# Moving the up-weight loads of a gate/up loop to SyncE's queue, and a later wait ahead of a scan chain

## The chip, the cores and the metric

The kernel runs on the eight cores of one Trainium2 chip. Each core runs the same program on its own sequence of 4096 rows; the cores exchange nothing. The metric is the device time of the slowest core in microseconds.

## The reference, cut to what matters

One layer: a feed-forward block, an attention-like block made of cumulative sums, and the same feed-forward block again, each on the layer-normed input and added to it.

```python
def _weight_quant(w):                      # three values: -s, 0, s
    scale = 1.0 / jnp.clip(jnp.mean(jnp.abs(w)), 1e-05)
    return jnp.clip(jnp.round(w * scale), -1.0, 1.0) / scale
def _act_quant(x):                         # 8 bits per row
    scale = 127.0 / jnp.clip(jnp.max(jnp.abs(x), axis=-1, keepdims=True), 1e-05)
    return jnp.clip(jnp.round(x * scale), -128.0, 127.0) / scale
def _L0_ffn_ref(x, w_gate, w_up, w_down):  # 1024 -> 4096 -> 1024
    gate = jax.nn.silu(_bitlinear(x, w_gate))
    return _bitlinear(gate * _bitlinear(x, w_up), w_down)
def _L0_attn_ref(x, ...):                  # 1024 -> 1024
    K = jnp.exp(_linear(x, Wk1, bk1))
    S = jnp.cumsum(K * x, axis=1) / (jnp.cumsum(K, axis=1) + 1e-06)
    Q = jax.nn.sigmoid(_linear(x, Wq1, bq1)); O_ar = S * Q
    K2 = sigmoid(0.02 * _linear(shift(x), Wk2, bk2) / 32)
    S2 = jnp.cumsum(K2 * (x - shift(O_ar)), axis=1)
    return _linear(O_ar + S2 * shift(q_act(Q)), Wproj, bproj)
x = x + 0.5 * ffn(ln(x)); x = x + attn(ln(x)); x = x + 0.5 * ffn(ln(x))
```

## The kernel before, in words

**Preparation.** SyncE loads the three feed-forward matrices in 1 MB pieces, VectorE and ScalarE turn them into three-valued bf16 weights, and GpSimd stores these in the HBM scratch tensors sc_g, sc_u and sc_d. This ends at about 500 us.

**Chunks.** The 4096 rows are taken in eight chunks of 512 (loop over c at the end of the file). A chunk lives in SBUF as xsb[c % 2] and goes through a first feed-forward pass, the attention stage and a second feed-forward pass. At a chunk's start SyncE waits (semaphore dO) until the y of the chunk before has been stored, and then issues the 2 MB load of the next chunk's x (L1140). At its end SyncE waits for VectorE and ScalarE and issues the 2 MB store of y (L1155). In chunk 7 there is no next x and so neither that wait nor that load. The second pass of a chunk also prepares the quantized input of the next chunk (pre_next), so that the next first pass can begin right behind its down matmuls.

**A feed-forward pass** (emit_ffn_rest). The gate/up loop has 16 steps k: eight output blocks ob of 512 columns, two halves icg of the contraction. A step runs 32 matmuls of 128x512 (gate L620, up L625) on one half of the arena sarena (halves bs = k % 2, each with 512 KB of gate and 512 KB of up weights). gu_load(k) waits until TensorE is through with that half (gu_arena_cT) and issues the gate load (L567) and the up load (L569), both on ScalarE's queue. gu_load(0) and (1) stand at the head of the pass, gu_load(k + 2) behind step k and, where k closes an output block, behind ScalarE's and VectorE's evacuation of that block (Silu L587, product L590, row maximum L596). Both loads of a step raise one semaphore, dGU[bs], for which TensorE waits ahead of the step. Then the products are scaled (L661), transposed (L421, L424) and rounded to integers (L454, L458), and the down loop runs 16 steps (L702) on loads of sc_d from ScalarE's queue (L683). VectorE adds the result to xsb (L715, L727). The loads of step k are called g and u with k behind them below: g0, u0, g1, u1, g2, u2.

**The attention stage** (emit_attn). The rows are taken in two halves th. emit_half_mms(th) runs the projections K, Q and K2 in that order (L772, weights loaded by GpSimd with aw_load, L752), and ScalarE evacuates each (L788). Both halves' projections are issued ahead of chain(0). chain(th) multiplies and scans on GpSimd (L838), VectorE (L849) and ScalarE, and wproj_mms applies the output projection. Each engine works through its instructions in the order of the program, so GpSimd comes to chain(0) only when it has issued the weight loads of both halves and the first two of the output projection.

Of the kernel before, what the change touches and what calls it, by code (L numbers as in the profile page):

```python
# [40 lines left out]
def build_nc(L=4096, T=512):  # L41
# [103 lines left out]
    dGU = [Sem(st, nc, "dGU0"), Sem(st, nc, "dGU1")]  # L145
# [11 lines left out]
    cS = Sem(st, nc, "cS")  # L157
    cT = Sem(st, nc, "cT")
    cG = Sem(st, nc, "cG")

    V, S, TE, SY, G = nc.vector, nc.scalar, nc.tensor, nc.sync, nc.gpsimd
# [299 lines left out]
    def xstage(tt):  # L461
        hs, ti = tt // 2, tt % 2
        return VT[:, :, hs * 256 + ti * 128:hs * 256 + ti * 128 + 128]
# [82 lines left out]
    def emit_ffn_rest(c, xb, p, pre_next=None, attn_next=None):  # L546
# [8 lines left out]
        gu_arena_cT = [cT.n, cT.n]  # L555
# [3 lines left out]
        def gu_load(k):  # L559
            ob_, icg_ = divmod(k, 2)  # L560
            bs = k % 2
            S.wait_ge(cT.h, gu_arena_cT[bs])
            src_g = bass.AP(sc_g, ob_ * (128 * 8 * 512) + icg_ * 4 * 512,
                            [[8 * 512, 128], [512, 4], [1, 512]])
            src_u = bass.AP(sc_u, ob_ * (128 * 8 * 512) + icg_ * 4 * 512,
                            [[8 * 512, 128], [512, 4], [1, 512]])
            dGU[bs].inc(S.dma_start(  # L567
                out=gsl[:, bs * 2048:(bs + 1) * 2048], in_=src_g), 16)
            dGU[bs].inc(S.dma_start(  # L569
                out=usl[:, bs * 2048:(bs + 1) * 2048], in_=src_u), 16)  # L570

        if c == 0:
            for s_, n_ in tern_done["gu"]:
                s_.wait(S, n_)
        gu_load(0)
        gu_load(1)

        hpart = smal[:, 256:288]
# [24 lines left out]
        for ob in range(8):  # L603
            for icg in range(2):
# [30 lines left out]
                if k + 2 < 16:  # L635
                    gu_load(k + 2)
# [101 lines left out]
    def emit_attn(c, xb, pre01_done=False):  # L738
# [21 lines left out]
        def proj(w_hbm, out_fm, out_off, func, bias_ap, scale, rhs_off, th):  # L760
            aw_load(w_hbm, 0)
            aw_load(w_hbm, 1)
            for dc in range(DC):
                kp = dc // 2
                bsel = kp % 4
                dAW[bsel].wait(TE)
                if dc == 0:
                    TE.wait_ge(cS.h, proj_evac_cS[0])
                    TE.wait_ge(cS.h, proj_evac_cS[1])
                tl_ = None  # L770
                for et in range(DC):
                    tl_ = TE.matmul(  # L772
                        out=pb[et][:, 0:HT],
                        lhsT=aw_tile(dc, et),
                        rhs=xn2T[:, dc, rhs_off + th * HT:
                                 rhs_off + th * HT + HT],
                        start=(dc == 0), stop=(dc == DC - 1))
                cT.inc(tl_)
                if dc % 2 == 1:
                    aw_arena_cT[bsel] = cT.n  # L780
                    if kp + 2 < 4:
                        aw_load(w_hbm, kp + 2)
            for eh in range(2):
                cT.wait(S)
                sl2 = None
                for ei in range(4):
                    et = eh * 4 + ei
                    sl2 = S.activation(  # L788
                        out=out_fm[:, et, out_off + th * HT:
                                   out_off + th * HT + HT],  # L790
                        in_=pb[eh * 4 + ei][:, 0:HT], func=func,
                        bias=bias_ap[:, et:et + 1], scale=scale)
                cS.inc(sl2)
                proj_evac_cS[eh] = cS.n

        def emit_half_mms(th):
            tt0 = th * 2
            transpose_quads(
                [([xstage(tt)[:, dc, :] for dc in range(DC)],
                  xn2T[:, :, 1 + tt * 128:1 + (tt + 1) * 128])  # L800
                 for tt in (tt0, tt0 + 1)])
            transpose_quads(
                [([xb[:, tt, dc * 128:(dc + 1) * 128] for dc in range(DC)],
                  VT[:, :, tt * 128:(tt + 1) * 128])
                 for tt in (tt0, tt0 + 1)])
            if th == 0:
                cV.wait(V)
                V.tensor_copy(out=xn2T[:, :, 0], in_=xnc)
                V.tensor_copy(out=QB[:, :, 0], in_=qc)
                cV.inc(V.tensor_copy(out=OAR[:, :, 0], in_=oarc))  # L810
            cV.wait(TE)
            cS.wait(TE)
            proj(wk1t, KB, 0, AF.Exp, b_k1, 1.0, 1, th)
            half_cS_K[th] = cS.n
            proj(wq1t, QB, 1, AF.Sigmoid, b_q1, 1.0, 1, th)
            proj(wk2t, K2B, 0, AF.Sigmoid, b_k2s, K2SCALE, 0, th)
            half_cS[th] = cS.n
            half_cV[th] = cV.n

        def chain(th):  # L820
# [7 lines left out]
                return (dl, KB[:, dl, o0:o0 + HT], KV[:, dl, o0:o0 + HT],  # L828
                        VT[:, dl, o0:o0 + HT], K2B[:, dl, o0:o0 + HT])

            G.wait_ge(cS.h, half_cS_K[th])
            G.wait_ge(cV.h, cV_pre)
            V.wait_ge(cS.h, half_cS_K[th])
            gkv = {}
            for l in GL:
                dl, KBl, KVl, VTl, K2l = lslices(l)
# [237 lines left out]

        wp_evac_cV = [cV.n, cV.n]
        half_cS = [cS.n, cS.n]
        half_cS_K = [cS.n, cS.n]
        half_cV = [cV.n, cV.n]
        if c == 0:
            for grp in (tern_done["gu"], tern_done["d"]):  # L1080
                for s_, n_ in grp:
                    s_.wait(G, n_)
        emit_half_mms(0)
        attn_pre_tts(xb, (2, 3))
        emit_half_mms(1)
        if DEBUG_ATTN and c == 0:
            cS.wait(SY)
# [11 lines left out]
        aw_load(wpt, 0)  # L1099
        aw_load(wpt, 1)  # L1100
        lanes0 = chain(0)
        wproj_mms(0, lanes0)
        aw_load(wpt, 0)
        aw_load(wpt, 1)
        lanes1 = chain(1)
        if DEBUG_ATTN and c == 0:
            cV.wait(SY)
# [27 lines left out]
    for c in range(NCH):  # L1135
        xb = xsb[c % 2]
        if c + 1 < NCH:
            if c >= 1:
                dO.wait(SY, 16 * c)
            dX[(c + 1) % 2].inc(SY.dma_start(  # L1140
                out=xsb[(c + 1) % 2][:, :, :],
                in_=x_hbm.ap()[(c + 1) * T:(c + 2) * T, :]
                .rearrange("(a p) d -> p a d", p=128)), 16)
        emit_ffn_rest(c, xb, c % 2,
                      attn_next=(lambda: attn_pre_tts(xb, (0, 1))))
        emit_attn(c, xb, pre01_done=True)
        emit_ffn_pre(c, xb, False, c % 2, skip01=True)
        pn = None
        if c + 1 < NCH:
            pn = (lambda cc: (lambda: emit_ffn_pre(cc, xsb[cc % 2], True,  # L1150
                                                   cc % 2)))(c + 1)
        emit_ffn_rest(c, xb, c % 2, pre_next=pn)
        cV.wait(SY)
        cS.wait(SY)
        dO.inc(SY.dma_start(  # L1155
            out=y_hbm.ap()[c * T:(c + 1) * T, :].rearrange("(a p) d -> p a d",
                                                           p=128),
            in_=xb[:, :, :]), 16)
# [29 lines left out]
```

## Time and profile before

| | us |
|---|---|
| median of 2 runs | 6725.0 (6717.08 to 6732.93) |
| the profiled execution, its own time | 6725.45 |
| its span on the slowest core (core 1) | 6724.2 |
| spans of the eight cores | 6644.5 to 6724.2 |
| TensorE busy | 4015.2 (60%) |
| VectorE / ScalarE / GpSimd busy | 2509.6 / 1721.7 / 476.8 |

Rows of the profile give the start and the length in us, the engine, the line of the kernel, the operation, out<-in by the program's names and the count; brackets give the idle time of the engine just before, and what ended it. ACTq, SPq and POOLq are the queues from which ScalarE, SyncE and GpSimd issue DMAs. PE is TensorE, DVE is VectorE, ACT is ScalarE, POOL is GpSimd. A matmul's duration overlaps that of the next one.

### The profile page before, as it was taken

The numbers are of one execution on the slowest core, as the hardware profiler recorded it, in microseconds if no ns is written. First come the engines' busy times: TensorE is split into PE (matmuls) and PEld (weight loads), VectorE is DVE, ScalarE is ACT, GpSimd is POOL, SyncE is SP. The second block draws the span as 40 slices with busy tenths as digits, with TensorE's granted clock in tenths as the row PEclk, the third lists the DMA queues.
The fourth block names the chain that finished last, engine by engine and source line by source line (L and its number), as shares of the span: only waits on it lengthen the run. The fifth ranks groups of instructions, "written<-read, shape, count | busy, mean of one in ns | idle before, by whom it ended". The sixth has DMA issues, their size and how long they took to land.

```text
span 6724.2 us, 56894 instructions; the slowest of 8 cores (6644.5 to 6724.2 us)
## 1 busy us (share of the span) xinstructions
PE 4015.2 (60%) x19026; PEld 2120.0 (32%) x19026; DVE 2509.6 (37%) x4103; ACT 1721.7 (26%) x2272; POOL 476.8 (7%) x505
## 2 busy tenths in 40 slices
PE   0007637675568647576377755686376763687456
PEld 0003414333233323344133332333233441333323
DVE  4543163223542344331642235322532316412442
ACT  4553113122131221231131221313122311312212
POOL 0000020001100020000200021000200012000200
PEclk6558869887779868798688967798688876898778
DMA  7992522425224243235224253143333252242522
GB/s 217 279 279 100 108 55 88 123 89 95 71 65 153 75 76 107 75 105 112 52 82 136 88 83 87 61 146 87 63 100 100 88 113 50 76 132 82 94 82 88
DMA packets 229226, 699.97 MB, mean 104 GB/s; under 512 B 22096, under 2 KB 22096, under 8 KB 224848
## 3 DMA queue, kind: packets, MB, share of 16 engines
q10 hardware_dynamic: 110592, 402.70, 19.2%
q0 software_dynamic: 76576, 159.41, 13.2%
q1 hardware_dynamic: 41776, 134.24, 6.4%
q8 instruction: 161, 2.64, 0.2%
q14 instruction: 121, 0.99, 0.1%
HBM read 788.55 MB, written 41.94 MB: 124 GB/s over the span
## 4 chain that ended last, share of the span: by engine, by line
PE 41%; DVE 21%; DMA 16%; ACT 14%; issue 7%; POOL 1%; DVEq 1%; ACTq 0%; SPq 0%; POOLq 0%
PE PB L620 11%; PE PB L625 11%; PE PB L702 9%; DMA sarena<-sc_d 8%; PE PB L772 5%; PE PB L421 4%; DMA sarena<-sc_u 3%; DVE pool L590 3%; ACT qi L454 2%; ACT poolb L458 2%; ACT pool L661 2%; ACT pool L788 1%; ACT pool L587 1%; DVE smal L596 1%; DMA pool<-wgt 1%
## 5 line engine op out<-in xcount | busy, mean ns | idle before, releaser
L620 PE MATMUL PB<-sarena,poolb 128*128 128x512 bf16 x4096 | 1587.8, 388 | 356.5 <-DMA sarena<-sc_u 250.6
L625 PE MATMUL PB<-sarena,poolb 128*128 128x512 bf16 x4096 | 1586.8, 387 | 0.0
L702 PE MATMUL PB<-sarena,poolb 128*128 128x512 bf16 x4096 | 954.1, 391 | 224.8 <-DMA sarena<-sc_d 224.0
L421 PE MATMUL PB<-ident,pool 128*128 128x128 f32 x2144 | 491.6, 365 | 963.8 <-ACT pool L535 368.0
L590 DVE SCALAR_TENSOR_TENSOR pool<-PB,smal,pool 128x512 f32<-128x512 f32 x512 | 381.9, 746 | 1356.3 <-ACT pool L587 1356.3
L620 PEld LDWEIGHTS PB<-sarena,poolb 128*128 128x128 bf16 x4096 | 407.2, 99 | 926.5 <-issue 487.3
L587 ACT ACTIVATE pool<-PB,smal 128x512 f32<-128x512 f32 x512 | 327.0, 686 | 1436.5 <-PE PB L625 1405.4
L421 PEld LDWEIGHTS PB<-ident,pool 128*128 128x128 f32 x2144 | 375.0, 195 | 1003.4 <-issue 1001.9
L702 PEld LDWEIGHTS PB<-sarena,poolb 128*128 128x128 bf16 x4096 | 397.6, 100 | 777.0 <-issue 371.1
L625 PEld LDWEIGHTS PB<-sarena,poolb 128*128 128x128 bf16 x4096 | 406.8, 99 | 478.8 <-issue 38.9
L772 PE MATMUL PB<-poolb 128*128 128x256 bf16 x3072 | 422.8, 308 | 159.8 <-ACT pool L788 125.4
L715 DVE SCALAR_TENSOR_TENSOR xsb<-PB,smal,xsb 128x512 f32<-128x512 f32 x64 | 43.6, 744 | 1155.1 <-PE PB L702 1155.1
L772 PEld LDWEIGHTS PB<-poolb 128*128 128x128 bf16 x3072 | 332.9, 110 | 249.4 <-issue 175.7
L438 DVE TENSOR_SCALAR qi<-PB,smal 128x512 int32<-128x512 f32 x320 | 240.3, 751 | 434.7 <-PE PB L424 420.0
L596 DVE TENSOR_REDUCE smal<-pool 128x1 f32<-128x512 f32 x512 | 351.2, 686 | 54.0 <-DVE pool L590 1.4
L1049 PE MATMUL PB<-poolb 128*128 128x512 bf16 x512 | 202.4, 574 | 262.2 <-DMA poolb<-wpt 150.2
L752 POOL DMA_DIRECT2D poolb<-wk1t x64 | 45.8, 720 | 4364.5 <-PE PB L702 4273.0
L454 ACT ACTIVATE qi<-PB,smal 128x512 int32<-128x512 f32 x320 | 220.6, 690 | 156.0 <-PE PB L424 136.0
L661 ACT ACTIVATE pool<-pool,smal 128x4096 f32<-128x4096 f32 x64 | 232.2, 3698 | 61.3 <-DVE smal L645 61.3
L1036 PE MATMUL PB<-bprow,onesrb 1*128 1x512 bf16 x64 | 29.8, 615 | 352.1 <-DVE poolb L960 352.1
L458 ACT ACTIVATE poolb<-qi,smal 128x512 bf16<-128x512 int32 x320 | 231.6, 724 | 31.3 <-ACT qi L454 2.2
L424 PE MATMUL PB<-ident,pool 128*128 128x128 f32 x672 | 238.2, 354 | 0.0
(141 smaller groups left out, 3013.5 us busy)
## 6 DMA issues: line engine op xcount, KB each, us to landing
sarena<-sc_g ACTq DMA_DIRECT2D x256, 512.0 KB, 4.3
sarena<-sc_u ACTq DMA_DIRECT2D x256, 512.0 KB, 5.5
sarena<-sc_d ACTq DMA_DIRECT2D x256, 512.0 KB, 3.9
pool<-wgt SPq DMA_DIRECT2D x32, 1024.0 KB, 10.8
pool<-wut SPq DMA_DIRECT2D x32, 1024.0 KB, 11.9
pool<-wdt SPq DMA_DIRECT2D x32, 1024.0 KB, 11.1
poolb<-wk1t POOLq DMA_DIRECT2D x64, 512.0 KB, 7.5
poolb<-wq1t POOLq DMA_DIRECT2D x64, 512.0 KB, 7.9
```

Source lines behind the costliest of these rows:

```text
L421: TE.transpose(out=PB[:, b * 1024 + j * 128: b * 1024 + (j + 1) * 128], in_=s_, identity=ident[:, :])
L438: cV.inc(V.tensor_scalar(out=qiV[:, 0:w_], in0=pt, scalar1=dcol, scalar2=None, op0=ALU.add))
L454: cS.inc(S.activation(out=qiS[:, 0:w_], in_=pt, func=AF.Identity, bias=dcol))
L458: cS.inc(S.add(out=dst, in_=qiS[:, 0:w_], add=nm128_ap))
L587: cS.inc(S.activation(out=sl, in_=pb[ttg * 4 + (tt % 2)][:, :], func=AF.Silu, scale=cg[:, tt:tt + 1]))
L590: cV.inc(V.scalar_tensor_tensor(out=hbuf[:, tt, ob_ * 512:(ob_ + 1) * 512], in0=pb[ttg * 4 + 2 + (tt % 2)][:, :], scalar=cu[:, tt:tt + 1], ...
L596: cV.inc(V.reduce_max(out=hpart[:, tt * 8 + ob_:tt * 8 + ob_ + 1], in_=hbuf[:, tt, ob_ * 512:(ob_ + 1) * 512], axis=AXX, apply_absolute_va ...
L620: TE.matmul(out=pb[ttg * 4 + (tt % 2)][:, :], lhsT=aq[:, tt, ic, :], rhs=gsl[:, bsel * 2048 + ic4 * 512: bsel * 2048 + (ic4 + 1) * 512], s ...
L625: tl_ = TE.matmul(out=pb[ttg * 4 + 2 + (tt % 2)][:, :], lhsT=aq[:, tt, ic, :], rhs=usl[:, bsel * 2048 + ic4 * 512: bsel * 2048 + (ic4 + 1) ...
L661: cS.inc(S.activation(out=hbuf[:, tt, :], in_=hbuf[:, tt, :], func=AF.Identity, scale=s2v[:, tt:tt + 1]))
L702: tl_ = TE.matmul(out=pb[tt * 2 + obk][:, :], lhsT=hq[:, tt, ic, :], rhs=dsl[:, bsel * 2048 + ic2 * 1024 + obk * 512: bsel * 2048 + ic2 * ...
L772: tl_ = TE.matmul(out=pb[et][:, 0:HT], lhsT=aw_tile(dc, et), rhs=xn2T[:, dc, rhs_off + th * HT: rhs_off + th * HT + HT], start=(dc == 0), ...
```

## The change

Two edits. First, the up load of each step is issued from SyncE's queue, behind a wait of its own for TensorE; the gate load stays on ScalarE's. Second, the start of chain(th) waits until ScalarE has evacuated K2, the last of the three projections, where it waited for K, the first.

```diff
@@ gu_load
             dGU[bs].inc(S.dma_start(
                 out=gsl[:, bs * 2048:(bs + 1) * 2048], in_=src_g), 16)
-            dGU[bs].inc(S.dma_start(
+            SY.wait_ge(cT.h, gu_arena_cT[bs])
+            dGU[bs].inc(SY.dma_start(
                 out=usl[:, bs * 2048:(bs + 1) * 2048], in_=src_u), 16)
@@ emit_half_mms
             proj(wk1t, KB, 0, AF.Exp, b_k1, 1.0, 1, th)
-            half_cS_K[th] = cS.n
             proj(wq1t, QB, 1, AF.Sigmoid, b_q1, 1.0, 1, th)
             proj(wk2t, K2B, 0, AF.Sigmoid, b_k2s, K2SCALE, 0, th)
             half_cS[th] = cS.n
@@ chain
-            G.wait_ge(cS.h, half_cS_K[th])
+            G.wait_ge(cS.h, half_cS[th])
             G.wait_ge(cV.h, cV_pre)
-            V.wait_ge(cS.h, half_cS_K[th])
+            V.wait_ge(cS.h, half_cS[th])
```

## Rows read from the trace of the kernel before

**Rows 1.** Waits, all engines: engine line waited for: us in total, times, longest us.
```profile
PE PB L620 <- DMA sarena<-sc_u: 250.6, 25, 102.7
```

**Rows 2.** Timeline of the end of chunk 1 and the start of chunk 2.
```profile
2065.66 0.33 ACTq L567 DMA_DIRECT2D sarena<-sc_g  x1
2066.01 0.45 ACTq L569 DMA_DIRECT2D sarena<-sc_u  x1
2066.55 0.39 ACTq L567 DMA_DIRECT2D sarena<-sc_g  x1
...
2071.38 0.38 SPq L1155 DMA_DIRECT2D y<-xsb  x1
...
2074.47 0.59 PE L620 MATMUL PB<-sarena,poolb 128*128 128x512 bf16 x1 [8.89 <-DMA sarena<-sc_u]
...
2081.89 0.37 SPq L1140 DMA_DIRECT2D xsb<-x  x1
```

**Rows 3.** DMA issues of rows 2 (x: at 5194.85), last number us to landing.
```profile
sarena<-sc_g ACTq DMA_DIRECT2D x1, 512.0 KB, 6.2
sarena<-sc_u ACTq DMA_DIRECT2D x1, 512.0 KB, 7.7
sarena<-sc_g ACTq DMA_DIRECT2D x1, 512.0 KB, 8.5
y<-xsb SPq DMA_DIRECT2D x1, 2048.0 KB, 10.4
xsb<-x SPq DMA_DIRECT2D x1, 2048.0 KB, 12.7
```

**Rows 4.** DMAs of whole span: landing of y, x and sc_u (L569); sc_g's median.
```profile
DMA to landing us min/median/max: 6.6/9.4/10.9
DMA to landing us min/median/max: 8.9/11.2/19.9
DMA to landing us min/median/max: 4.6/5.5/11.2
sarena<-sc_g ACTq DMA_DIRECT2D x256, 512.0 KB, 4.3
```

**Rows 5.** Timeline of the last of the seven boundaries, into chunk 7.
```profile
5976.27 0.38 SPq L1155 DMA_DIRECT2D y<-xsb  x1
...
5978.24 0.59 PE L620 MATMUL PB<-sarena,poolb 128*128 128x512 bf16 x1 [7.77 <-DMA sarena<-sc_u]
```

**Rows 6.** Timeline of the start of the second pass of chunk 1.
```profile
1777.69 0.27 PE L424 MATMUL PB<-ident,pool 128*128 128x128 f32 x1
...
1780.21 0.33 ACTq L567 DMA_DIRECT2D sarena<-sc_g  x1
...
1787.63 0.58 PE L620 MATMUL PB<-sarena,poolb 128*128 128x512 bf16 x1 [9.66 <-DMA sarena<-sc_u]
```

**Rows 7.** Timeline of TensorE: waits inside the gate/up loop.
```profile
2117.57 0.38 PE L620 MATMUL PB<-sarena,poolb 128*128 128x512 bf16 x1 [0.56 <-DMA sarena<-sc_u]
...
5206.99 0.59 PE L620 MATMUL PB<-sarena,poolb 128*128 128x512 bf16 x1 [5.05 <-DMA sarena<-sc_u]
...
5995.85 0.38 PE L620 MATMUL PB<-sarena,poolb 128*128 128x512 bf16 x1 [2.02 <-DVE smal L596]
```

**Rows 8.** Timeline of the end of the preparation and the start of chunk 0.
```profile
478.88 0.47 SPq L1140 DMA_DIRECT2D xsb<-x  x1
...
507.81 0.58 PE L620 MATMUL PB<-sarena,poolb 128*128 128x512 bf16 x1 [102.71 <-DMA sarena<-sc_u]
```

**Rows 9.** Timeline of the attention stage of chunk 1: ScalarE, then GpSimd.
```profile
1594.84 3.04 ACT L788 ACTIVATE pool<-PB,bsb 128x256 f32<-128x256 f32 x8 [10.14 <-PE PB L772]
...
1644.53 0.71 POOL L752 DMA_DIRECT2D poolb<-wpt  x1 [2.30 <-PE PB L772]
1645.26 2.69 POOL L838 TENSOR_TENSOR pool<-pool 128x512 f32<-128x512 f32 x2
```

**Rows 10.** Stretch: busy (x) of PE, PEld, DVE, ACT, POOL; PEclk, DMA, GB/s.
```profile
507.80:514.00 6.20, 6.19 (x16) 2.22 (x17) 0.00 (x0) 0.00 (x0) 0.00 (x0) 0.55 0.43 174
```

More of the change, by code:

```diff
@@ L1076, in emit_attn @@
         half_cS = [cS.n, cS.n]
-        half_cS_K = [cS.n, cS.n]
         half_cV = [cV.n, cV.n]
```

## Prediction

> **What bounds the kernel now.** I read the waits first. The time is made of stages in a row: in each chunk of 512 rows two feed-forward passes and an attention stage, and TensorE is the engine that the others follow inside a pass. The change touches the gate/up loop, so the question is what TensorE waits for there. The table of waits gives 250.6 us in 25 waits of L620 for sc_u [rows 1]. That sum misleads: 102.7 us of it is one wait at the start of chunk 0, which ends the weight preparation [rows 8], and fifteen more are the first matmul of a pass: 57.5 us for the seven first passes of chunks 1 to 7 (8.9 us in [rows 2]) and 78.4 us for the eight second passes (9.7 us in [rows 6]). The other nine come to 12.0 us: seven short ones inside the loop such as the 0.56 us at 2117.57, together 4.6 us, and two at step k = 2 behind a boundary, 2.34 and 5.05 us [rows 7]. So in its steady part the loop does not wait for weights; what it loses to DMA is lost at its starts and at step k = 2 of the first pass.
>
> Next the timeline at the end of a chunk, for one of the seven boundaries [rows 2]. The last down matmul ends at 2065.6. ScalarE's queue sends g0 at 2065.66 and u0 at 2066.01, at once, since it waits only for TensorE. VectorE writes the residual, and SyncE, which by the program has nothing else to do in the chunk and waits for that, sends the 2 MB store of y at 2071.38. TensorE starts at 2074.47, when u0 has landed. Then SyncE waits for the store to land, and sends the 2 MB load of x at 2081.89. This is the place to watch: u0 goes out 5.4 us ahead of the store today.
>
> **Part 1: the up loads move to SyncE's queue.** All 256 of them, each 512 KB, leave ScalarE's queue, and each gets a wait of its own on TensorE there. By the program's order, at a chunk's end that puts them behind four things: the wait for VectorE's last residual write, the issue of y, the wait for y to land, and the issue of x. Everything queued behind (u0, u1, then u2) is needed by the first matmuls of the next pass.
>
> *Boundaries, chunks 1 to 6.* Counted from the issue of y. The store takes 6.6 us at its fastest, which is the last one, with nothing beside it, 9.4 at the median and 10.9 at most [rows 4]. At the boundary it now shares the engines with 2 MB of g0, u0, g1, u1; then only g0 and g1 go early, some 5 us ahead of it, so I take 7.0. The issue of x follows 0.1 us after the landing (10.4 us landing [rows 3], 10.5 from issue to issue [rows 2]). The load of x takes 8.9 us [rows 4] to 12.7 us [rows 3] at the six boundaries; TensorE stands still, so no new g load competes, and I take 8.9. Do u0's packets go behind those of x? On ScalarE's queue g0, u0, g1, issued at 2065.66, 2066.01 and 2066.55, take 6.2, 7.7 and 8.5 us and so land at 2071.9, 2073.7 and 2075.1 [rows 2, 3]: in order, 1.85 and 1.35 us apart, though all were out within a microsecond. That is what a queue in order looks like, so u0 lands about 1.6 us after x. Sum: 7.0 + 0.1 + 8.9 + 1.6 = 17.6 us after y's issue. Today TensorE starts 3.1 us after it at the boundary of [rows 2] and 2.0 at the seventh and last [rows 5]; the mean of the first six is 2.5 (3.2, 3.1, 4.1, 1.7, 1.5, 1.3). Loss 15.1 us, times six = 91 us.
>
> The Trainium skill (DMA: Bandwidth & Descriptors, Queues, rings and completion order) says that each queue has a ring of its own on each engine, that descriptors of a ring are consumed in order and that an engine takes turns between rings. By that rule u0 is behind x on SyncE's ring; without it the loss would be that of rival 1. The landings just quoted agree.
>
> *Boundary of chunk 7.* There is no further x to load, and the program has no wait for y there. u0 is only behind the store: 7.0 + 1.6 = 8.6, less today's 2.0 [rows 5], so 6.6 us, say 7. All boundaries: 98 us.
>
> *Starts of the second passes, eight of them.* The last transpose is issued at 1777.69. ScalarE first finishes its evacuations and sends g0 at 1780.21, 2.2 us after TensorE is done; the first matmul comes at 1787.63 [rows 6]. SyncE stands free there and would send u0 and u1 at about 1778.1 and 1778.5. What is then late is g0, which has half as much ahead of it and beside it. Bounds: 4.3 to 6.2 us to land (the median for g in [rows 4]; g0 in [rows 3]), so 1784.5 to 1786.4, a gain of 1.2 to 3.1. I take 2.0, eight times: 16 us.
>
> *Start of chunk 0.* x is issued at 478.88 and takes 19.9 us (the longest in [rows 4]), so it lands near 498.8 and u0 about 500.4; g0 goes out as today, after ScalarE's last work of the preparation. TensorE starts at 507.81 now [rows 8]; with g0 alone on ScalarE's queue I take 2 us less (0 to 3). So here the queue order is hidden behind the preparation.
>
> *Inside the loop.* Ahead of step k = 2 after a boundary the idle time is 2.02 to 5.05 us [rows 7]; 2.02 is VectorE's evacuation and remains. The seven sum to 21.1, less 7 x 2.02 = 7 us, which goes because x is already in when g2 and u2 are sent. The small waits for u (4.6 us) go for the most part: 4 us. ScalarE is relieved of 0.45 us per load, but TensorE doesn't wait for that time, so nothing for it.
>
> The Trainium skill (the same page, Issuing engines are not separate DMA queues) holds that starting DMAs from several engines saves little but the sequencer's issue time. By it alone the eight starts would give 8 x 0.45 = 4 us and not 16, and the net would be 12 us worse. The row differs in one thing: here ScalarE is held by its evacuations for 2.2 us, so an idle queue starts that much sooner.
>
> *The clock.* Longer idling costs nothing more: the first matmul takes 0.59 us after 8.9 us idle [rows 2] and 0.58 us after 102.7 us [rows 8], against 0.38 us inside the loop [rows 7], and after the long one the granted clock of the first 6 us is 0.55 [rows 10], near the lower of its two levels (1.2 of 2.4 GHz). Where the third step no longer starts cold there may be up to 8 us to gain in all; I take none.
>
> **Part 2: the chain waits for K2 rather than for K.** I cost this at nothing. Both halves' projections are issued ahead of the first chain. For half 0, ScalarE's last evacuation of K2 runs from 1594.84 for 3.04 us, so to 1597.9; but GpSimd, in order, must first send its weight loads for half 1 and for the output projection, the last at 1644.53 after a wait for TensorE, and its first multiply of the chain is at 1645.26, with VectorE behind it [rows 9]. Slack 47 us. Half 1's chain starts later still. The cover is that queue of weight loads. Were it gone, the new wait would hold back each first chain by at most the two projections and evacuations between K and K2, some 26 us (twice the 10.1 us that ScalarE waits for a projection and the 3.0 us of its evacuation, [rows 9]), so 8 x 26 = 210 us; no such gap is open now.
>
> **Sum.** +91 + 7 - 16 - 2 - 7 - 4 = +69 us. The profiled execution took 6725.45 us (span 6724.2), the median of the runs is 6725.0; so 6794 us, 1.0% more.
>
> **Rivals.**
> 1. *u0 does not wait for x's packets, only for the store.* For it: only the loads of one queue are shown in order, and they are of one size. Against it: the same rows. y 6.6 to 7 + 0.1, x's issue 0.4, then 4.6 (fastest landing of u, [rows 4]): 11.7 after y, loss 9.2, times six = 55, the last 4; with gains of 29 to 48 us the net is +11 to +30: about 6750 us.
> 2. *Slower by over 2%: full contention at the boundary.* One mechanism: store and load keep their longest times because the neighbouring cores are in the same phase. y 10.9, x 12.7, u0 1.9: 25.6, loss 23.1, six times 139, the last 11, gains of only 10: +139, about 6864 us. It decides if a boundary loses over 26 us with my gains, or 22 with the smallest. The worst rows reach it only if all come together.
> 3. *Faster: the early u loads win.* All waits for u outside chunk 0's start are 148 us, but 57 of these lie at the seven boundaries, where the program's order forbids a gain: even the fastest rows give 11.7 against 2.5. The rest, 78 us at the second passes and 12 inside, would have to go almost whole: 90 less 59 gives -31, 6694 us, and that is still within 2%. For it nothing speaks but that SyncE is idle; against it, g still waits for ScalarE.
> 4. *The chain's new wait binds*: +210 us, against 47 us of slack.
>
> **How the numbers follow.** My forecast 0.64 (6765 to 6825), rival 1 0.18, rival 2 0.14 (of it 0.10 beyond 2%), rival 3 0.03 (0.01 beyond), rival 4 0.01. About 2% either way (134.5 us) is what a measurement of this kernel can tell from no change. Faster 0.01, within 0.88, slower 0.11. The range 6745 to 6850 takes in rival 1's upper part and rival 2's lower part.
>
> **What would show it.** In the changed kernel's timeline u0 of chunks 1 to 6 should stand behind x on SyncE's queue, x about 7 us after y, and L620's first wait be about 24 us long in place of 8, named for sc_u; in the second passes the wait should be 7 to 8 us, named for sc_g; L838 at the same distance behind L752. I am wrong if u0 lands before x does, if y keeps taking 10 us, or if L838 starts on ScalarE's release.

## The result, and the profile after

The changed kernel takes 6773.9 us (median of 20 runs, 6747 to 6813) against 6724.6 us before (19 runs, 6691 to 6775). The ratio is 1.0069, with a 95% interval of 1.0049 to 1.0088: 46 us slower by the ratio, and within 2%. The profiled execution took 6800.1 us, its span on the slowest core (core 5) is 6798.8.

TensorE's waits at the first line of the gate/up loop (which is now L621), in the table of waits: engine, line, what it waited for, us in total, times, longest.

```profile
PE PB L621 <- DMA sarena<-sc_g: 173.4, 11, 103.3
PE PB L621 <- DMA sarena<-sc_u: 161.6, 7, 25.0
```

They answer [rows 1]: 250.6 us have become 335.0. The wait for sc_u is now seven waits alone, the seven chunk boundaries, up to 25.0 us each. All others, the start of chunk 0 (103.3 us) and the eight second passes among them, are named for sc_g.

The timeline of the boundary ahead of chunk 2, to be laid beside [rows 2]:

```profile
2076.00 0.81 ACTq L567 DMA_DIRECT2D sarena<-sc_g  x2
...
2081.72 0.39 SPq L1154 DMA_DIRECT2D y<-xsb  x1
...
2090.31 0.38 SPq L1139 DMA_DIRECT2D xsb<-x  x1
2090.78 0.93 SPq L570 DMA_DIRECT2D sarena<-sc_u  x2
...
2100.90 0.59 PE L621 MATMUL PB<-sarena,poolb 128*128 128x512 bf16 x1 [24.98 <-DMA sarena<-sc_u]
```

The DMAs of it, the last number being us from issue to landing, to be laid beside [rows 3]:

```profile
sarena<-sc_g ACTq DMA_DIRECT2D x1, 512.0 KB, 4.1
y<-xsb SPq DMA_DIRECT2D x1, 2048.0 KB, 8.5
xsb<-x SPq DMA_DIRECT2D x1, 2048.0 KB, 8.0
sarena<-sc_u SPq DMA_DIRECT2D x1, 512.0 KB, 9.6
```

g0 is there at 2080.1. u0 is issued 14.8 us after g0's issue, behind the store of y, the wait for it and the load of x, and lands at 2100.4, 2.1 us after x.

The boundary ahead of chunk 7, where no x is loaded, answers [rows 5]:

```profile
6039.96 0.39 SPq L1154 DMA_DIRECT2D y<-xsb  x1
6040.44 1.51 SPq L570 DMA_DIRECT2D sarena<-sc_u  x2
...
6051.05 0.59 PE L621 MATMUL PB<-sarena,poolb 128*128 128x512 bf16 x1 [16.89 <-DMA sarena<-sc_u]
```

The second pass of chunk 1 answers [rows 6]. The wait has shrunk from 9.7 to 8.0 us and now ends with g:

```profile
1797.98 0.79 SPq L570 DMA_DIRECT2D sarena<-sc_u  x2
...
1800.20 0.81 ACTq L567 DMA_DIRECT2D sarena<-sc_g  x2
1805.87 0.58 PE L621 MATMUL PB<-sarena,poolb 128*128 128x512 bf16 x1 [7.96 <-DMA sarena<-sc_g]
```

The attention stage of chunk 1 answers [rows 9]: ScalarE's last evacuation of K2 for half 0 is the first row, and GpSimd's first multiply still follows its weight loads, 0.7 us behind the last one, 45 us after that evacuation.

```profile
1616.97 3.03 ACT L789 ACTIVATE pool<-PB,bsb 128x256 f32<-128x256 f32 x8 [9.25 <-PE PB L773]
...
1664.71 0.71 POOL L753 DMA_DIRECT2D poolb<-wpt  x1 [1.79 <-PE PB L773]
1665.45 2.69 POOL L838 TENSOR_TENSOR pool<-pool 128x512 f32<-128x512 f32 x2
```

A core's total wanders from one execution to the next (standard deviation 15 to 34 us over 21 executions of the changed kernel), so the stages were taken from the profiled executions of all eight cores and averaged. Us per core, cut at TensorE's first and last matmul of each loop:

| stage | before | changed | difference | forecast |
|---|---|---|---|---|
| waits at the first passes of chunks 1 to 6 | 47.1 | 143.4 | +96.3 | +91 |
| the same, chunk 7 | 7.4 | 16.6 | +9.2 | +7 |
| waits at the eight second passes | 78.4 | 68.3 | -10.1 | -16 |
| until chunk 0 starts | 505.7 | 507.7 | +2.0 | -2 |
| gate/up loops, first passes | 989.0 | 974.1 | -14.9 | -11 with the next row |
| gate/up loops, second passes | 980.6 | 967.8 | -12.8 | |
| all else | 4067.9 | 4052.0 | -15.9 | 0 |
| mean span | 6676.1 | 6729.8 | +53.7 | +69 |

In parts of some profiled executions the cores of one die were granted 0.81 of the clock and their matmuls came 0.26 us apart in place of 0.22, which adds to the mean core's loops 1 us in the kernel before, 5 in the changed kernel (in the first passes' gate/up loops) and, among the runs below, 17 in x_late, 27 in before_x_held and 29 in y_late.

The row "until chunk 0 starts" holds two things. From the issue of g0 to TensorE's start it takes 8.8 us before and 7.1 in the changed kernel, so 1.7 us less. But the preparation let g0 go out 3.7 us later; in the other runs on which g0 waits for the same work that moment moves by as much (491.6 to 499.6 us).

One thing about the edit is seen only at chunk 0. ScalarE waits there for the stores of sc_g and sc_u before it issues the first loads; the up loads on SyncE's queue have no such wait. In this trace it did no harm: on every core the last store of sc_u had landed over 115 us before u0 went out.

### The profile page after: what moved, and what is told of

It reads as the page before. It is cut to its first block, busy times and chain, and to the rows that moved or that the text cites. A ratio compares the mean times of both kernels' runs of the same rounds, so it can differ in the third digit from the quotient of the medians.

```text
span 6798.8 us, 57150 instructions; the slowest of 8 cores (6679.0 to 6798.8 us)
## 1 busy us (share of the span) xinstructions
PE 3994.8 (59%) x19026; PEld 2102.9 (31%) x19026; DVE 2509.2 (37%) x4103; ACT 1718.0 (25%) x2272; POOL 477.4 (7%) x505
## 4 chain that ended last, share of the span: by engine, by line
PE 40%; DVE 21%; DMA 17%; ACT 14%; issue 7%; POOL 1%; DVEq 1%; ACTq 0%; SPq 0%; POOLq 0%
PE PB L621 11%; PE PB L626 11%; PE PB L703 8%; DMA sarena<-sc_d 8%; PE PB L773 4%; PE PB L421 4%; DVE pool L591 3%; ACT qi L454 2%; ACT pool L662 2%; ACT poolb L458 2%; DMA poolb<-wq1t 2%; DVE smal L597 1%; DMA pool<-wut 1%; ACT pool L588 1%; ACT pool L789 1%
## 5 line engine op out<-in xcount | busy, mean ns | idle before, releaser
L621 PE MATMUL PB<-sarena,poolb 128*128 128x512 bf16 x4096 | 1593.1, 389 | 435.7 <-DMA sarena<-sc_g 173.4
L421 PE MATMUL PB<-ident,pool 128*128 128x128 f32 x2144 | 484.7, 361 | 968.6 <-ACT pool L535 366.5
L621 PEld LDWEIGHTS PB<-sarena,poolb 128*128 128x128 bf16 x4096 | 407.9, 100 | 1008.0 <-issue 591.1
L773 PE MATMUL PB<-poolb 128*128 128x256 bf16 x3072 | 395.8, 294 | 170.9 <-ACT pool L789 125.2
L773 PEld LDWEIGHTS PB<-poolb 128*128 128x128 bf16 x3072 | 317.3, 105 | 249.5 <-issue 188.4
## 6 DMA issues: line engine op xcount, KB each, us to landing
pool<-wdt SPq DMA_DIRECT2D x32, 1024.0 KB, 10.8
```

Source lines behind the costliest of these rows:

```text
L421: TE.transpose(out=PB[:, b * 1024 + j * 128: b * 1024 + (j + 1) * 128], in_=s_, identity=ident[:, :])
L621: TE.matmul(out=pb[ttg * 4 + (tt % 2)][:, :], lhsT=aq[:, tt, ic, :], rhs=gsl[:, bsel * 2048 + ic4 * 512: bsel * 2048 + (ic4 + 1) * 512], s ...
L773: tl_ = TE.matmul(out=pb[et][:, 0:HT], lhsT=aw_tile(dc, et), rhs=xn2T[:, dc, rhs_off + th * HT: rhs_off + th * HT + HT], start=(dc == 0), ...
```

## The experiments

Line numbers shift by a few from kernel to kernel. Each ratio is to the kernel before, run on the same chip.

### One part of the change alone

**Run load_only**: the up loads move, the chain's wait stays at K.

```diff
@@ the changed kernel, chain
-            G.wait_ge(cS.h, half_cS[th])
+            G.wait_ge(cS.h, half_cS_K[th])
-            V.wait_ge(cS.h, half_cS[th])
+            V.wait_ge(cS.h, half_cS_K[th])
```

> The up loads move to SyncE's queue, the chain's wait stays at K. Theory A (the chain's wait costs and gives nothing): as the changed kernel, 6774 us, ratio 1.007 to the kernel before, the attention stage 1917 to 1923 us a core. Theory B (part of what the changed kernel gave back beside its starts, some 50 us a core, comes from the later wait): up to 13 us slower than the changed kernel, and the down loops and the attention stage back at the sums of before.

Measured: 6779.6 us, ratio 1.0092 (1.0061 to 1.0124). The boundary waits are 141.5 and 16.4 us, the second starts 70.1, the loops 971.8 and 968.4, all as in the changed kernel. "All else" is some 6 us below before.

**Run wait_only**: the chain's wait moves, the up loads stay on ScalarE's queue.

```diff
@@ the kernel before, chain
-            G.wait_ge(cS.h, half_cS_K[th])
+            G.wait_ge(cS.h, half_cS[th])
-            V.wait_ge(cS.h, half_cS_K[th])
+            V.wait_ge(cS.h, half_cS[th])
```

> The chain's wait moves to K2, the up loads stay on ScalarE's queue. Theory A: 6725 us, ratio 1.000, GpSimd's first multiply right behind its last weight load. Theory B: some 10 us faster. If the new wait binds anywhere: up to 210 us slower.

Measured: ratio 0.9997 (0.9965 to 1.0029), boundary waits 44.3 and 7.3 us, second starts 78.9. The chain's wait costs and gives nothing; theory B falls, since load_only keeps the gains without it. "All else" is some 4 us above before here. Across the two halves of the change it therefore went -6 and +4. Over all thirteen profiled kernels it lies between 4052 and 4075 us, so the -16 of the table (10 in the down loops, 6 in the attention stage) is most likely the spread between executions; no run isolates it.

### What stands ahead of u0 on SyncE's queue

**Run x_late**: the load of x, and its wait for y, are put behind the first pass.

```diff
@@ the changed kernel, loop over c
-        if c + 1 < NCH: ... dO.wait(SY) ... load of the next x on SyncE
         emit_ffn_rest(c, xb, c % 2, attn_next=...)
+        load_x()          # the same wait and load
         emit_attn(c, xb, pre01_done=True)
```

> The changed kernel with the wait for y and the load of x on SyncE's queue moved behind the first pass of the chunk, so that u0 stands behind the store of y alone. If u0 waits for what stands ahead of it on its queue, all seven boundaries look like the last one now: TensorE's first wait is 16 to 17 us in place of 24, six times 7.5 us less, so 6729 us, ratio 1.000 to 1.001. If the wait for u0 were not due to x, no change: 6774 us.

Measured: 6751.1 us, ratio 1.0045 (1.0016 to 1.0074). The first six boundaries wait 99.4 us in place of 143.4, 16.6 us each, like the seventh (16.3). They came out 44 us shorter, as expected. The total, expected at 6729, fell by only half of that. 5 us are lost at another place, found under y_late. In the profiled execution, 11 us are the slower matmuls of two cores in the down loops, named under the table. The interval spans 39 us, and the rest is not explained.

**Run u_first**: the store of y also goes behind u0 and u1 of the next pass, so nothing is ahead of them.

```diff
@@ emit_ffn_rest
         gu_load(0)
         gu_load(1)
+        if head is not None:
+            head()        # waits for, and stores, the y of the chunk before
@@ loop over c: load_x() behind the first pass, as in x_late
```

> As the last one, and the store of y moved behind u0 and u1 of the next pass too, so that nothing stands ahead of them. If only the order on SyncE's queue costs, the boundaries fall back to 7 to 8 us or less and the gains of the changed kernel remain (10 us at the second starts, some 25 us in the gate/up loops): 6690 us, ratio 0.994 to 0.996. If those gains came from x and y being away from the boundary or from the long rest of TensorE there, the ratio is 0.999 to 1.001.

Measured: 6672.2 us, ratio 0.9923 (0.9891 to 0.9955), so faster than both kernels, and 18 us under the 6690 expected. Boundary waits 45.7 and 7.6 us, as before the change, second starts 70.5, loops 979.0 and 963.1. Its start of chunk 1:

```profile
1273.60 0.80 SPq L571 DMA_DIRECT2D sarena<-sc_u  x2
1273.60 0.84 ACTq L568 DMA_DIRECT2D sarena<-sc_g  x2
...
1279.33 0.39 SPq L1140 DMA_DIRECT2D y<-xsb  x1
...
1281.81 0.58 PE L624 MATMUL PB<-sarena,poolb 128*128 128x512 bf16 x1 [8.29 <-DMA sarena<-sc_g]
```

Both queues issue in the same instant, and the store follows. The loss of the change came from what stood ahead of u0 on its queue; the gains stay.

**Run x_on_pool**: x goes out at the same moment as in the changed kernel, but from GpSimd's queue. This was meant to tell the order within a queue from the traffic of x.

```diff
@@ the changed kernel, loop over c
                 dO.wait(SY, 16 * c)
+                dO.wait(G, 16 * c)
-            dX[(c + 1) % 2].inc(SY.dma_start(
+            dXG[(c + 1) % 2].inc(G.dma_start(
```

> The changed kernel, but the next x is loaded from GpSimd's queue, at the same moment (both queues wait for y to land); u0 and u1 keep their place on SyncE's queue with nothing between y and them. Theory A (a queue hands out its packets in order, so u0 stood behind the 2 MB of x): u0 shares the engines with x in place of following it and lands some 6 us after its issue in place of 9.6, TensorE's first wait falls from 24 to 20 or 21 us, six times 3.5 us, so 6753 us. Theory B (u0 waits for the traffic of x wherever it is queued): 24 us and 6774 us as before.

Measured: 6730.1 us, ratio 1.0040 (1.0007 to 1.0073). The timeline of the boundary ahead of chunk 2:

```profile
2063.41 0.39 SPq L1156 DMA_DIRECT2D y<-xsb  x1
...
2071.22 0.79 SPq L571 DMA_DIRECT2D sarena<-sc_u  x2
2071.65 0.76 POOL L1141 DMA_DIRECT2D xsb<-x  x1 [330.43 <-DMA y<-xsb]
...
2075.89 0.59 PE L622 MATMUL PB<-sarena,poolb 128*128 128x512 bf16 x1 [18.28 <-DMA sarena<-sc_u]
```

and u0's landing, in us from its issue:

```profile
sarena<-sc_u SPq DMA_DIRECT2D x1, 512.0 KB, 4.1
```

u0 lands 4.1 us after its issue here and 4.7 as the mean of 48 boundaries, in place of 9.6, and TensorE waits 18.5 us a boundary in place of 23.9. The total fell by more than was expected (6753): 5.4 us a boundary in place of 3.5 make 11 of the 23 us, and the interval spans 44.

But the run does not put x's traffic beside u0. The DMA view gives packets, MB and share by queue; q1 carries SyncE's DMAs, q10 ScalarE's and q0 GpSimd's. The first row is from u0's issue to its landing, the other two are the next microsecond:

```profile
q1 hardware_dynamic: 231, 0.88, 72.1%
q1 hardware_dynamic: 53, 0.16, 51.2%
q0 software_dynamic: 40, 0.16, 49.7%
```

x, issued at 2071.65, moves its first packet at 2075.5, when u0 has landed; on the mean of 48 boundaries that is 4.1 us after x's issue. So the run shows what u0 takes with no x ahead of it and none beside it, and by itself it doesn't refute theory B. The kernel before does. At its boundary of [rows 2] x is issued at 2081.89 and g2, on another queue, 2.5 us later:

```profile
2084.39 0.33 ACTq L567 DMA_DIRECT2D sarena<-sc_g  x1
```

Landings of these two, x and g2, us from issue, and the packets of both queues from 2088.00 to 2092.70:

```profile
xsb<-x SPq DMA_DIRECT2D x1, 2048.0 KB, 10.8
sarena<-sc_g ACTq DMA_DIRECT2D x1, 512.0 KB, 7.7
q10 hardware_dynamic: 286, 1.05, 54.5%
q1 hardware_dynamic: 206, 0.78, 40.4%
```

g2 is there at 2092.1 and x at 2092.7: it overtook x from behind. Over the first six boundaries of all eight cores g2 lands before x in 40 of 48, on the mean 1.5 us before it, though it was issued 1.7 us behind it. In the changed kernel u0, 0.5 us behind x on x's own queue, lands after x in 48 of 48, 1.5 us on the mean. So theory B in its strict form falls, and with it a first-come order over all queues: what is behind x waits for all of x only on x's queue. The traffic is not free either. g2's first packet moves 3.7 us after its issue with x in flight, and 1.0 us after it where x is held back (run before_x_held below). What u0 would take behind x on another queue, no run shows.

### What x does beside g2 and u2

**Run before_x_late**: the kernel before, with load_x() placed as in x_late.

```diff
@@ the kernel before, loop over c
         emit_ffn_rest(c, xb, c % 2, attn_next=...)
+        load_x()          # in place of the wait and load ahead of the pass
```

> The kernel before, with only the load of x (and its wait for y) moved behind the chunk's first pass. If the waits of 2 to 5 us at step k = 2 were due to x running beside g2 and u2, TensorE's waits there fall from 18.5 to some 14 us a core and the first passes' loops are 5 to 10 us shorter, ratio 0.999. If they were due to y or to ScalarE's late issue, no change in them.

Measured: ratio 0.9965 (0.9934 to 0.9996), waits at k = 2 of 25.1 us a core against 25.3. (The expectations have 18.5 for 25.3: that sum leaves out two of the eight cores, whose traces lack some matmul records, and still divides by eight. The other six alone give 24.7.) Before one reads "not x" out of this, the timeline ahead of chunk 1 says why it shows nothing:

```profile
1280.19 0.38 SPq L1157 DMA_DIRECT2D y<-xsb  x1
1290.23 0.37 SPq L1141 DMA_DIRECT2D xsb<-x  x1
```

x went out where it always had. On a queue with nothing else in the pass, a later place in the program is no later in time. The run has a use all the same: it has the schedule of before and yet an interval that ends at 0.9996, so these ratios can't be trusted below about 0.4%, and smaller effects are read from the stages.

**Run before_x_held**: the same, with a wait that does hold it.

```diff
+        cT.wait(SY)       # the last down matmul of the first pass
         load_x()
```

> The kernel before, with the load of x held until the last down matmul of the chunk's first pass has run (SyncE waits for TensorE ahead of it); in run before_x_late nothing held it and it went out at the old moment. If x beside g2 and u2 causes the longer waits at step k = 2 of the first passes, u2 lands 5.5 us after its issue there as in the second passes, in place of 9.0, and the waits fall from 18.5 to some 12 to 14 us a core. If y causes them, or ScalarE's queue, they stay at 18.5. In total at most 10 us: ratio 0.998 to 1.001.

Measured: ratio 0.9967 (0.9938 to 0.9995). x goes out 245 us after y, and the wait at k = 2 of chunk 1 is that for VectorE alone:

```profile
1275.77 0.38 SPq L1158 DMA_DIRECT2D y<-xsb  x1
1521.09 0.37 SPq L1141 DMA_DIRECT2D xsb<-x  x1
...
1295.41 0.38 PE L620 MATMUL PB<-sarena,poolb 128*128 128x512 bf16 x1 [2.02 <-DVE smal L596]
```

u2 lands 5.8 us after its issue in place of 9.0 (mean of 56 passes), and the waits at k = 2 of the first passes fall from 25.3 to 16.2 us a core, which is VectorE's 2.0 in each of the eight passes. x beside them was the cause. The first passes' loops fall by 10.9 us; with 12 us less idling and 43 fewer half-speed matmuls a core, at 0.21 us each (34 of them behind the stop, 18 for 52), it should be some 21, and the slower matmuls named under the table take about 10 of it back.

### Improving on u_first, and the clock

**Run y_late**: u_first with the store of y behind the first pass as well.

```diff
@@ u_first
-            head()
@@ loop over c
+        if c >= 1:
+            store_y(c - 1, y_at)
         load_x()
```

> Run u_first with the store of y behind the first pass too, so beside the start of the attention stage. In u_first the waits for g at step k = 2 come to some 7 us a core; if y beside g2 causes them, they go: 6665 us, ratio 0.991 to 0.992. If the store then slows the weight loads of the attention stage, that stage is longer by as much and the ratio stays at 0.992 or rises.

Measured: 6678.4 us, ratio 0.9960 (0.9933 to 0.9987). The waits for g in the first passes' loops stay at 7.6 us. Sorted by step, 5.2 of them are at k = 15 and none at k = 2, in u_first 5.5 at k = 15. So y is not their cause, and the step named in the expectation was wrong: what lies beside step 15 is x, which goes out right behind u15. The ratio is higher than u_first's; the second thing expected, a longer attention stage, is not seen on cores 4 to 7, none of which was granted 0.81 (1917.1 against 1918.6 us), and the difference is not explained.

**Run u_first_x_held**: u_first with the cT wait of before_x_held ahead of load_x().

```diff
@@ u_first
+        cT.wait(SY)
         load_x()
```

> Run u_first with the load of x held until the last down matmul of the first pass. In u_first x goes out right behind u15 and TensorE waits 5.5 us a core for g at step k = 15 of the first passes. If x beside g15 causes that, the wait goes and the first passes' loops fall from 979 to some 972 us a core: 6667 us, ratio 0.991 to 0.992. If not, the loops stay at 979.

Measured: 6671.5 us, ratio 0.9936 (0.9909 to 0.9963). The wait at k = 15 is gone (5.5 to 0.0 us), the first loops fall from 979.0 to 975.0. The total doesn't resolve that.

**Run both_on_sync**: u_first with the gate loads on SyncE's queue too; SyncE also gets the wait for the stores of the scratch weights ahead of the first ones.

```diff
@@ u_first, gu_load
-            S.wait_ge(cT.h, gu_arena_cT[bs])
+            SY.wait_ge(cT.h, gu_arena_cT[bs])
-            dGU[bs].inc(S.dma_start(out=gsl...
+            dGU[bs].inc(SY.dma_start(out=gsl...
-            SY.wait_ge(cT.h, gu_arena_cT[bs])
```

> Run u_first with the gate loads on SyncE's queue too, so that neither waits for ScalarE's evacuations. If the second passes' starts (8.6 us of wait) are held by g0 behind ScalarE, they fall to 6 to 7 us: 8 x 2 = 16 us less, 6656 us, ratio 0.990. If the landing of four loads in a row sets them, they stay at 8 us and the ratio at 0.992. The clock: if the moment of the start decides whether TensorE loses its clock in the 2.0 us stop at step k = 2, the share of passes that lose it changes though that stop doesn't.

Measured: 6677.7 us, ratio 0.9934 (0.9901 to 0.9968). The second starts fall to 60.6 us, 9.9 less than in u_first, so ScalarE's evacuations did hold g0. But the second loops rise from 963.1 to 974.6 us and take all of it back. Inside them the idle time is the same (54.8 against 54.4 us). What differs is the speed of the matmuls. Counting those that take over 0.5 us (0.43 us from one to the next, in place of 0.22), in the second passes, per core over eight passes (the wait at the start is that of one pass):

| run | wait at the start, us | slow in step 0 | slow after the stop at k = 2 | that stop, us | second loops |
|---|---|---|---|---|---|
| before | 9.8 | 91 | 46 | 16.1 | 980.6 |
| changed | 8.5 | 74 | 14 | 16.2 | 967.8 |
| u_first | 8.8 | 66 | 6 | 16.3 | 963.1 |
| both_on_sync | 7.6 | 85 | 35 | 16.2 | 974.6 |
| start_held | 8.8 | 61 | 2 | 16.3 | 963.8 |

Three more kernels have the second passes of before (wait_only, before_x_late, before_x_held): 40, 36 and 29 slow behind the stop. Two more have those of the changed kernel (load_only, x_late): 12 and 12. So the 46 is at the high end of its kind, and the difference stands.

**Run start_held** tests whether the moment of the start makes the difference. Five activations on a scratch tile, whose result nothing uses, delay the second passes of both_on_sync.

```diff
@@ both_on_sync, behind gu_load(1)
+        if attn_next is None:
+            for w_ in (1024, 1024, 1024, 1024, 512):
+                cS.wait(S)
+                cS.inc(S.activation(out=silu2[:, 0:w_], in_=silu2[:, 0:w_],
+                                    func=AF.Identity))
```

> Run both_on_sync with five activations on a scratch tile, whose result is not used, put on ScalarE ahead of the second passes, so that TensorE begins them some 1.3 us later, 8.9 us after the last transpose in place of 7.6. If the moment of the start decides whether TensorE loses its clock in the 2.0 us stop at step k = 2, the half-speed matmuls there fall from 33 to 10 or less a core, the second loops from 975 to some 964 us, and that pays for the 8 x 1.3 = 10 us of waiting: no change in the total. If the clock does not hang on it, the loops stay at 975 us and the kernel is 10 us slower.

Measured: 6668.2 us, ratio 0.9924 (0.9891 to 0.9958). The starts wait 70.3 us in place of 60.6, the loops take 963.8 in place of 974.6: 9.7 us of delay are paid for by 10.8 us of clock. Behind the stop 2 matmuls a core are slow in place of 35 (the expectation counted 33). The start and step k = 2 of chunk 1's second pass, in both_on_sync:

```profile
1758.06 0.58 PE L624 MATMUL PB<-sarena,poolb 128*128 128x512 bf16 x1 [7.17 <-DMA sarena<-sc_u]
...
1776.33 0.58 PE L624 MATMUL PB<-sarena,poolb 128*128 128x512 bf16 x1 [2.03 <-DVE smal L600]
```

and in start_held:

```profile
1764.83 0.59 PE L629 MATMUL PB<-sarena,poolb 128*128 128x512 bf16 x1 [9.10 <-ACT pool L584]
...
1782.22 0.38 PE L629 MATMUL PB<-sarena,poolb 128*128 128x512 bf16 x1 [2.03 <-DVE smal L605]
```

Both stops are 2.03 us. After the first the matmul takes 0.58 us, after the second 0.38; the first pass needs 18.3 us to that point and the second 17.4.

## Why the prediction was right, point by point

**The boundaries: right in mechanism, 7.5 us short in all.** Measured from the issue of y, mean of 48 boundaries on eight cores: y lands at 7.4 us (7.0 forecast), x is issued 0.1 later, lands 8.5 us after that (8.9), u0 1.5 us after x (1.6). That makes 17.5, where 17.6 was forecast. But 17.6 was u0's landing and I took it for TensorE's start, which comes 0.6 us later (18.1); "today" had that delay in it. And today's start is 2.05 us after y on the mean core, not the 2.5 of the slowest. So 16.05 us a boundary and not 15.1. At chunk 7, u0 lands 2.6 us after y and not 1.6, and the same 0.6 us is missing: +9.2 in place of 7.

**The order on the queue.** The changed kernel itself shows u0 landing behind x at all 48 boundaries, and g2 in the kernel before, from another queue, passes x; so u0 waited for the whole of x because it was behind it on the same queue. Rival 1 fell with that. Its price, for u0 without x, was about right: TensorE starts 12.7 us after y in x_on_pool, a loss of 10.7 against the 9.2 worked out, where the 0.6 us is missing too. By the Trainium skill (DMA: Bandwidth & Descriptors, Queues, rings and completion order) a queue's ring is consumed in order, and the runs agree: 1.5 us behind x on its own queue, 1.5 us ahead of it from another.

**Rival 2** (full contention) didn't come: y got faster (9.7 to 7.4 us from issue to landing), since it had less beside it (in u_first, with all four loads ahead of it again, 9.2), and no boundary wait on any core was over 25.2 us.

**The second starts: too large.** 16 us forecast, 10.1 measured, 1.3 each in place of 2.0. g0 goes out where it did, 2.3 us after the last transpose, and lands 5.5 us after its issue on the mean of 64 passes (4.4 before, when the up loads did not go out ahead of it), inside my bounds. But here too I took the landing for TensorE's start, which comes 0.7 us later. load_only gives 8.3 us in all, u_first 7.9.

**Chunk 0: right in the stage, hidden in the sum.** From g0's issue to TensorE's start it is 1.7 us less, where 2 was forecast; the later end of the preparation, 3.7 us, made +2.0 of it.

**Inside the loops: the cause named was right, the size half.** The 7 us at k = 2 came, and more (25.3 to 16.0 us on the mean core), and before_x_held shows that x beside g2 and u2 made them. The small waits gave 5 us, forecast 4. But I gave the clock 0 us, with "up to 8 us" left aside for the third step, and this is the term that was mis-sized. Between before and the changed kernel, 84 fewer matmuls a core run at half speed (62 behind the stop at k = 2, 22 in step 0), at 0.21 us each 18 us. With 14 us less idling that makes 32; less the 4 us more of slower matmuls named under the table it is the 28 us by which the loops shrank. The step of the working that failed is "I take none": the third step's clock was named and then put at nothing without a reason, and "Longer idling costs nothing more", read from the first matmul of a pass, says nothing of how many slow ones follow. Behind the stop the clock hangs on two things, each with half of the 62. In the first passes it is the length of the stop: in the three kernels where x goes out early (before, wait_only, before_x_late) a stop of 3.4 us or more loses the clock in 67 of 75 passes, and in 37 of the 43 that had begun with 10 or fewer half-speed matmuls, while a shorter one does so in 1 of 52 of these; holding x back (before_x_held) takes the slow matmuls behind it from 52 to 18 a core with the start unchanged. In the second passes the stop is the same, and it is when the pass began (start_held).

**Rival 3** (faster) was wrong for this change, but u_first shows what it lacked: with u0 and u1 ahead of y, all the gains stand and the kernel is 0.8% faster.

**Part 2 at nothing: right**, by wait_only and by GpSimd's row.

**The sum.** +69 forecast, +54 between the eight-core means, +46 by the ratio. The boundaries cost 7.5 us more than forecast, the second starts gave 6 less, and chunk 0's start 4 less, by the preparation; the loops gave 17 more, nearly all of it clock. The rest, 16 us over the stages that nothing touched, is not explained: the two halves of the change run alone show -6 and +4 there. So the forecast total came close in part by luck: costs at the boundaries and starts 17 us above the forecast met 33 us of gains that it did not foresee.

## What to carry to other kernels

When a load moves to an idle queue, read the program for what that queue will be holding at the moment when the load is urgent: here an "idle" queue held a wait, a 2 MB store, its completion and a 2 MB load, and 16 us a boundary followed. The remedy is to issue the urgent loads first and the bulk transfers behind them, with a real wait where they should start later, because on an empty queue a later place in the program delays nothing. A moved load must also take along the waits that its old engine did for it, here those for the stores of the scratch weights. And look at the clock before crediting or blaming a few microseconds of stall: an earlier start can be taken back in full.

## What the runs showed of the hardware that was not expected

- **The same stop keeps or loses TensorE's clock.** A pass begins with 5 to 14 half-speed matmuls (128x512) after 7 to 25 us of rest; they come 0.43 us apart at a granted clock of 0.50, the later ones 0.22. Sorting the 832 second passes of all thirteen traces by that number: with 10 or fewer, the 2.0 us stop some 16 us later is followed by 8 or 9 more in 9 of 564; with 11 in 42 of 55; with 12 or more in 206 of 213. And the number goes with how long TensorE has rested ahead of the pass. After 7.8 to 9.2 us the stop loses the clock in 13 of 416 passes, after 9.2 to 9.6 in 65 of 167, after 9.6 to 10.8 in 138 of 156, below 7.8 in 39 of 78. Of the second passes of before 56 of 64 lie at 9.2 to 10.8 us, of both_on_sync 56 of 64 below 7.8, of start_held 62 of 64 at 7.8 to 9.2. In the first passes the loss doesn't sort by the rest; why, the runs don't show. The Trainium skill (TensorE: Matmul & The Clock Gate, the part on the clock gate) says that the monitor which sets the clock is not restarted by the kernel and that the count of slow matmuls varies with the start, and names 6, 11 or 14 for one kernel; the counts here agree.
- **A bulk load beside two small ones on another queue**: 512 KB (u2) landed 9.0 us after its issue with the 2 MB of x alongside, 5.8 without. The first packet of g2 moved 3.7 us after its issue with x in flight, 1.0 without.
- **The same 2 MB load from GpSimd's queue starts later**: its first packet moved 4.1 us after its issue (x_on_pool), from SyncE's queue 1.3 (before); means of 48.
- **A store with less beside it**: 2 MB of y in 9.7 us with four loads ahead of it, the last of which lands 4.5 us after its issue; 7.4 with two, which have just landed.
